# A graph network on one core: the attention vector of the score stage in PSUM, own rows transposed in pairs

**Profiler page.** How to read it: one execution, slowest core, us unless ns; L and a number is a source line. 1 busy time by engine, 2 the same in 40 slices (tenths; PEclk the granted TensorE clock), 3 DMA queues, 4 the chain that set the end, 5 groups by cost and what they waited for, 6 DMA issues and landing times. The chain is left out here.

```text
span 5640.8 us, 89039 instructions
## 1 busy us (share of the span) xinstructions
PE 4068.9 (72%) x26272; PEld 3535.4 (63%) x26272; DVE 3539.0 (63%) x9258; ACT 2206.3 (39%) x5554; POOL 2857.5 (51%) x2867
## 2 busy tenths in 40 slices
PE   6700666748877777777739999972388868886888
PEld 5600666648875555555537777751388868886888
DVE  8964577747775656666659999988444434443444
ACT  6745566634452323333214444546322212221222
POOL 0021776367757777777700000001477757766775
PEclk9955777778887888888869999985688878887888
DMA  8022888768873323333222222224466646664665
GB/s 205 0 51 60 180 194 191 172 130 186 186 161 73 68 67 69 69 68 68 64 35 49 54 52 52 55 60 112 94 131 132 131 100 130 131 126 101 133 127 114
DMA packets 1695961, 589.73 MB, mean 105 GB/s; under 512 B 1606839, under 2 KB 1626102, under 8 KB 1695498
## 3 DMA queue, kind: packets, MB, share of 16 engines
q1 hardware_dynamic: 1189958, 380.24, 30.8%
q10 hardware_dynamic: 416196, 116.81, 9.6%
q0 software_dynamic: 89600, 90.32, 8.2%
HBM read 378.26 MB, written 222.06 MB: 106 GB/s over the span
## 5 line engine op out<-in xcount | busy, mean ns | idle before, releaser
L1944 POOL DMA_INDIRECT early<-node_g,src_w x1176 | 1147.9, 976 | 448.8 <-issue 357.6
L2604 POOL COPY x_sb<-fbxn 128x448 f32 x56 | 31.5, 562 | 1132.4 <-DVE fbxn L2663 1132.4
L1091 POOL DMA_INDIRECT fscat<-node_g,early x392 | 451.1, 1151 | 170.8 <-issue 118.9
L1206 DVE TENSOR_TENSOR fslz<-bank,fsy 128x512 f32<-128x512 f32 x448 | 266.8, 621 | 423.6 <-ACT fsy L1182 416.6
L1093 POOL DMA_INDIRECT fscat<-node_g,early x392 | 443.4, 1131 | 125.8 <-issue 125.8
L1944 POOL DMA_INDIRECT l1ring<-node_g,src_w x392 | 374.3, 955 | 209.5 <-issue 119.3
L1944 POOL DMA_INDIRECT l0ring<-node_g,src_w x392 | 379.3, 968 | 150.6 <-issue 127.2
L1182 ACT ACTIVATE fsy<-bank 128x512 f32<-128x512 f32 x448 | 243.7, 544 | 466.4 <-PE bank L1142 227.5
L2390 PE MATMUL bank<-early,faS 128*128 128x256 f32 x1568 | 354.8, 384 | 0.0
L2390 PEld LDWEIGHTS bank<-early,faS 128*128 128x128 f32 x1568 | 294.4, 191 | 73.2 <-issue 35.2
L2021 PE MATMUL bank<-l3S,l3msg 128*128 128x128 f32 x1568 | 234.3, 319 | 119.7 <-DVE l3msg L2158 118.4
(11 more groups left out here) (328 smaller groups left out, 11031.5 us busy)
## 6 DMA issues: line engine op xcount, KB each, us to landing
node_g<-amax ACTq DMA_DIRECT2D x168, 224.0 KB
edge_h<-early SPq DMA_DIRECT2D x168, 224.0 KB
early<-node_g,src_w POOLq DMA_INDIRECT x1176
l0msg<-edge_a SPq DMA_DIRECT2D x56, 256.0 KB
l0msg<-edge_h SPq DMA_DIRECT2D x56, 256.0 KB
l1msg<-edge_h SPq DMA_DIRECT2D x56, 256.0 KB
alpha<-edge_h SPq DMA_DIRECT2D x56, 256.0 KB
l3win<-edge_h SPq DMA_DIRECT2D x56, 256.0 KB
```

What stands on the lines that cost most here:

```text
L1091: pool.indirect_dma_start(out=cat[:, s, t, 0:F], out_offset=None, in_=node_g, in_offset=bass.IndirectOffsetOnAxis(ap=src_i[:, col], axis=0 ...
L1206: v.tensor_tensor(lz[:, kind, t0:t1, :], z_bank(g)[:, 0:(t1 - t0) * HF].rearrange("p (t c) -> p t c", c=HF), y[:, g % 2, 0:t1 - t0, :], AL ...
L1944: pool.indirect_dma_start(out=ring[:, n % RING, t, :], out_offset=None, in_=table_in, in_offset=bass.IndirectOffsetOnAxis(ap=src_w[:, n * ...
L2604: nc.gpsimd.tensor_copy(x_sb[:, bass.ds(j * BODY + s * HS, HS), :], xn[:, s, :, :]).then_inc(x_kept[s], 1)
```

**Starting point.**

| what | us |
|---|---|
| median of 3 runs | 5642.65 (5642.24 to 5645.49) |
| profiled execution, own time | 5642.34 |
| profiled execution, span | 5640.8 |
| TensorE matmul busy | 4068.9 (72%) |
| VectorE busy | 3539.0 (63%) |
| GpSimd busy | 2857.5 (51%) |
| ScalarE busy | 2206.3 (39%) |

**Task.**

```python
x_l = (x @ W_l + b_l).reshape(n, H, F)
x_r = (x @ W_r + b_r).reshape(n, H, F)
...
src = jnp.concatenate([src0, jnp.arange(n, dtype=src0.dtype)])   # every node also has a loop
dst = jnp.concatenate([dst0, jnp.arange(n, dtype=dst0.dtype)])
ea = jnp.concatenate([edge_attr, loop_attr], axis=0)
e_emb = (ea @ W_e).reshape(-1, H, F)
m = jax.nn.leaky_relu(x_l[src] + x_r[dst] + e_emb, NEG_SLOPE)
alpha = jnp.einsum('ehf,hf->eh', m, att)
```

**Change tried.** The attention vector is copied once into PSUM bank 3, and the product reads it there. Own rows are transposed two tiles at a time: the two 128x64 tiles side by side give one 128x128 transpose, so seven transposes into banks 2 and 3 become four into bank 2 (a zero tile fills the last pair), and ScalarE copies the two halves of the partitions, even and odd tiles, apart.

```diff
--- before.py
+++ after.py
@@ -1036,7 +1036,7 @@
                 two = lambda name: [sm(f"{name}{s}") for s in range(2)]
                 cat = tb("cat", [P, 2, HS, 2 * F]); catT = tb("catT", [P, HS * P])
                 eaT = tb("eaT", [F + 1, 2, HS * P])
-                self_n = tb("self_n", [P, 2, HS, F]); selfT = tb("selfT", [P, 2, HS * P])
+                self_n = tb("self_n", [P, 2, HS + 1, F]); selfT = tb("selfT", [P, 2, (HS + 1) * P])
                 lz = tb("lz", [P, 2, HS, HF]); ones3 = tb("ones3", [3, P], bf16)
                 y = tb("y", [P, 2, 2, HF])
                 gathered, kept, ea_in, self_in, loop_in = two("gathered"), two("kept"), two("ea_in"), two("self_in"), two("loop_in")
@@ -1050,6 +1050,7 @@
                 OWN, EDGE = 0, 1
                 block_no = lambda n, kind, k: (2 * n + kind) * NB + k
                 z_bank = lambda g: bank[4 + g % 4]
+                att_ps = bank[3][:, 0:HF].unsqueeze(1).to_broadcast((P, HS, HF))
 
                 @block.sync
                 def _(sp):
@@ -1057,10 +1058,10 @@
                         s, at = n % 2, slice(n * HS * P, (n + 1) * HS * P)
                         if n >= 2:
                             sp.wait_ge(self_turned, n - 1)
-                        sp.dma_start(self_n[:, s, :, :], tiles(node_g[at, :])).then_inc(self_in[s], 16)
+                        sp.dma_start(self_n[:, s, 0:HS, :], tiles(node_g[at, :])).then_inc(self_in[s], 16)
                         if n >= 2:
                             sp.wait_ge(z_ok, block_no(n - 2, OWN, NB))
-                        sp.dma_start(selfT[F:2 * F, s, :], loop_rows[:, at]).then_inc(loop_in[s], 16)
+                        sp.dma_start(selfT[F:2 * F, s, 0:HS * P], loop_rows[:, at]).then_inc(loop_in[s], 16)
                         if n >= 2:
                             sp.wait_ge(z_ok, block_no(n - 2, EDGE, NB))
                         sp.dma_start(eaT[0:F, s, :], a["edge_attr_T"][:, at]).then_inc(ea_in[s], 16)
@@ -1100,9 +1101,8 @@
                         pe.wait_ge(self_in[s], 16 * (n // 2 + 1))
                         if n >= 1:
                             pe.wait_ge(selfT_ok, n)
-                        for b, (t0, t1) in enumerate(CH):
-                            for t in range(t0, t1):
-                                ins = nc.tensor.transpose(bank[2 + b][0:F, (t - t0) * P:(t - t0 + 1) * P], self_n[:, s, t, :], ident[:, :])
+                        for k in range(NB):
+                            ins = nc.tensor.transpose(bank[2][:, k * P:(k + 1) * P], self_n[:, s, 2 * k:2 * k + 2, :].rearrange("p t f -> p (t f)"), ident[:, :])
                         ins.then_inc(self_turned, 1)
 
                     def turn_edges(n):
@@ -1161,8 +1161,10 @@
                         act.wait_ge(self_turned, n + 1)
                         if n >= 2:
                             act.wait_ge(z_ok, block_no(n - 2, OWN, NB))
-                        for b, (t0, t1) in enumerate(CH):
-                            ins = A.copy(selfT[0:F, n % 2, t0 * P:t1 * P], bank[2 + b][0:F, 0:(t1 - t0) * P])
+                        turned = bank[2][:, 0:NB * P].rearrange("p (k c) -> p k c", k=NB)
+                        by_half = selfT[0:F, n % 2, :].rearrange("p (k t c) -> p k t c", t=2, c=P)
+                        for half in range(2):
+                            ins = A.copy(by_half[:, :, half, :], turned[half * F:(half + 1) * F, :, :])
                         ins.then_inc(selfT_ok, 1)
 
                     def turned_edges(n):
@@ -1196,6 +1198,8 @@
                     v = nc.vector
                     v.memset(ones3[:, :], 1.0)
                     v.memset(eaT[F:F + 1, :, :], 1.0)
+                    v.memset(self_n[:, :, HS:, :], 0.0)
+                    v.tensor_copy(bank[3][:, 0:HF], attb[:, :])
                     v.drain()
                     v.sem_inc(padded, 1)
 
@@ -1210,7 +1214,7 @@
                     def scores(n, kind):
                         leaky(n, kind)
                         to = (amax, alpha)[kind][:, n * HS:(n + 1) * HS, :]
-                        v.tensor_tensor(lz[:, kind, :, :], lz[:, kind, :, :], attb[:, :].unsqueeze(1).to_broadcast((P, HS, HF)), ALU.mult)
+                        v.tensor_tensor(lz[:, kind, :, :], lz[:, kind, :, :], att_ps, ALU.mult)
                         v.drain()
                         v.tensor_reduce(to, lz[:, kind, :, :].rearrange("p t (h f) -> p t h f", h=HEADS), AX.X, ALU.add).then_inc(scored, 1)
 
```

**Effect.** New time over old: 0.973, so faster.

| | us |
|---|---|
| before, median of 8 runs | 5643.02 (5639.93 to 5658.03) |
| changed, median of 8 runs | 5491.55 (5485.05 to 5503.7) |
| ratio | 0.973 (0.9719 to 0.9742) |
| span of the profiled execution, before and changed | 5640.8 and 5500.7 |

The kernel became 151.5 us faster.

The account below looks back on a forecast made before the run. The prediction took GpSimd's queue of gathers in the edge stage as the bound: 5642.65 - 149.7 = 5493 us, put at 5495 with a little kept back, range 5482 to 5535 us.

Parts of the forecast that it names:

- What holds a gather: Edge stage: gathers beside the product wait because both its operands lie in SBUF; with the vector in PSUM, 0.95 us each.
- The rival: Edge stage: the product's length holds gathers, not its operands' place; time stays at 5645 us; within 0.2% was given 0.05.
- The sum: Whole kernel: 784 gathers fall from 894.5 to 744.8 us, and all 149.7 us freed reaches the end.
- The 2 us that it kept back: Edge stage: a few gathers wait for TensorE or land late, moving the forecast from 5493 to 5495 us.
- TensorE's slack: Edge stage: TensorE waits 4.6 us a strip for gathered rows, more than the 2.7 us saved, so GpSimd stays the limit.
- What was said to be off the path: Fewer transposes, wider ScalarE copies, two small fills before the loop and perhaps a slower product add nothing to the time.
- a perhaps slower product: VectorE in the edge stage: reading PSUM may slow the product slightly, covered by over 7 us a strip to spare.

**Why the prediction was right.**

**The main cause.** GpSimd issues 784 gathers back to back and sets the pace of the stage, and VectorE's product with the attention vector held up those that began while it ran, because both of its inputs lay in SBUF. With the vector in PSUM the gathers took 741.5 us instead of 894.5, and the kernel went from 5643.0 to 5491.6 us. Put back to SBUF with all else left as changed, it took 5639.3 us and the gathers 895.0 us. With one of the two products put back it took 5558.1 us and the gathers 810.7 us. So gather time came back as about as much kernel time: 153.5 us of it as 147.8, and 69.2 as 66.6.

**What holds a gather.** The prediction took this from two neighbouring rows: 2.49 us beside the product, 0.95 us beside a maximum with one input in PSUM. The kernel with one product of each kind confirms it within 9 us: three VectorE instructions of 2.02 us each, and only the one with two SBUF inputs stretched a gather, to 2.50 us. The rival, that the length of the product does it, falls by the same rows. In the kernel before, 109 gathers were held, and every one ended 0.82 us after its product, as the prediction read from one of them. With each product cut into seven pieces, which reads the vector from SBUF without the broadcast form, the longest gather took 1.22 us, and a held one ended 0.81 to 0.82 us after a piece: the broadcast is not the cause, and the hold lasts until an instruction ends. The Trainium skill, "SBUF — State Buffer", section "Who interferes with whom", states that a VectorE instruction with two SBUF inputs contends with a GpSimd instruction that reads SBUF, its second input coming through the shared read interface. The traces agree as far as they go: a gather, which takes its row numbers from SBUF, was 2.50 us under such an instruction and 0.94 us under one with a single SBUF input. That it is the reading of the row numbers that waits is not shown.

**The sum.** The prediction freed 149.7 us by setting every gather to 0.95 us. Measured were 153.0 us of gather time (they run at 0.946), 149.1 us from the first to the last gather and 151.5 us of kernel time. The 2 us that it kept back for gathers that wait for TensorE or land late were not needed: the profile puts 4.0 us of GpSimd's gaps down to transposes, but these are 13 of the 0.30 us gaps that lie before any gather. The stage gained 3.9 us less than the gathers because GpSimd's idle time between gathers grew by as much: six of its gaps are now about 2.0 us long, and of the gaps at the same six places before, three were 1.9 to 2.4 us and three 0.35 to 0.46 us. Why is not shown. The forecast of 5495 us was 3.5 us too high.

**TensorE's slack.** It was said that TensorE's wait for rows, 4.6 us a strip, would cover the 2.7 us saved. It shrank from 255.7 to 104.4 us, 1.9 us a strip on average, so GpSimd remained the limit. But that is little in hand: in 13 of the 56 strips TensorE's transposes did not wait for rows any more.

**What was said to be off the path.** The prediction put at nothing the paired transposes, the wider copies, two small fills and a perhaps slower product. It was right to: paired transposes with the vector still in SBUF gave a ratio of 0.9996 (0.9986 to 1.0005) to the kernel before. Two details went otherwise than put. The product from PSUM was not slower; its median went from 2025 to 2021 ns (min/median/max, before and changed):

```profile
L1213 DVE TENSOR_TENSOR fslz<-fslz,attb x112: 2024/2025/2100, 1714.1 to 2852.6; 128x1792 f32<-128x1792 f32 x112
```

```profile
L1217 DVE TENSOR_TENSOR fslz<-fslz,bank x112: 2020/2021/2023, 1716.0 to 2706.3; 128x1792 f32<-128x1792 f32 x112
```

And more than half of what the three saved transposes free on TensorE became a wait. The own rows' transposes used to run while ScalarE copied the edges' transposed rows out. With four of them (1.06 us instead of 1.70 in a strip, an estimated 36 us in 56 strips) TensorE waits for that copy 24.0 us in the stage, where it had waited 1.3 us.

The pairs matter in another way: they emptied PSUM bank 3, in which the attention vector now lies. They are what the change needs, not what it gains. Seven transposes with the vector in PSUM were not timed.

**What to carry to other kernels.**

Where GpSimd issues gathers back to back on the critical path, look for single long ones among equal ones (median 947 ns, longest 2.8 us) and for the VectorE instruction that they begin in. If that instruction reads two SBUF tensors, putting a constant operand into a free PSUM bank took the hold away here at no cost on VectorE (2021 ns against 2025). Without a free bank, cutting the instruction into short pieces gave most of it (5516.7 us of 5643.0 to 5491.6), paid with VectorE time: 274.6 us for the pieces where the whole products took 226.9.

**What the runs showed of the hardware.**

That seven pieces issued back to back would let the gathers through so well was not expected: with 784 pieces of 0.42 us the gathers lost 14.5 us in all and the longest took 1.22 us, against 153 us and 2.8 us under 112 whole products. The hold ends with each instruction and does not last over a run of them: all 162 held gathers ended 0.81 to 0.82 us after a piece did. As this sets where in a later piece the next gather begins, about 0.20 us into one of 0.42 us, each lost only 0.10 us on average.
